# A two-layer graph attention block: score factors and LayerNorm kept in PSUM, bias rows moved, and layer 1's rounded features made by VectorE

## The chip, the cores and the metric

The kernel runs on all 8 cores of one Trainium2 chip. Each core computes 4 of the 32 graphs on its own, and nothing is exchanged. The metric is the device time of the slowest core, in microseconds.

## The reference

For each graph x is 256 nodes x 256 features, and `adj` is one 256 x 256 matrix that all graphs share.

```python
def _gat_heads(x, adj, W, a):                # W: [H,F,O], a: [H,2O]
    Wh = jnp.einsum('bnf,hfo->bhno', x, W)
    f1 = jnp.einsum('bhno,ho->bhn', Wh, a[:, :O])
    f2 = jnp.einsum('bhno,ho->bhn', Wh, a[:, O:])
    e = f1[:, :, :, None] + f2[:, :, None, :]
    e = jnp.where(e > 0, e, LEAKY_ALPHA * e)
    e = jnp.where(adj[None, None] > 0, e, NEG_INF)
    attn = jax.nn.softmax(e, axis=-1)
    return jnp.einsum('bhnm,bhmo->bhno', attn, Wh)
h = jax.nn.elu(_gat_heads(enc_inputs, adj, W_heads, a_heads))      # 4 heads
h = jnp.transpose(h, (0, 2, 1, 3)).reshape(B, N, -1)
out = jax.nn.elu(_gat_heads(h, adj, W_out[None], a_out[None])[:, 0])
y = jnp.maximum(out @ w1 + b1, 0.0) @ w2 + b2 + out
gnn = layernorm(y) * ln_gamma + ln_beta
x = layernorm(x + gnn)
```

## The kernel before

The code is written per engine: each engine has small functions, one per step, with its semaphore waits inside, and below them one long list of calls, which is the order in which that engine works. g is the graph (0 to 3), h the head, q or mc or c a half or quarter of a tile, and item(g, h) counts the 16 pairs of graph and head. The lists of the four engines differ, and they, with the table BANK that gives each PSUM result one of 8 banks, are laid out by hand.

To keep float32 accuracy, each operand of a matrix product is split into a rounded part (`_hi`, a copy with type float32r) and the remainder (`_lo`, a subtraction), and each product is three matmuls: hi x hi, hi x lo, lo x hi. Most of the work off TensorE is this splitting.

Layer 1, per graph: `project` (4 pieces of 6 matmuls of 512 columns) makes Wh, split by `project_hi` on ScalarE and `project_lo` on VectorE. `f_rows` makes f1 and f2 for all heads at once, from x and the products u of W and a (VectorE `u_heads`, then `u_split`). `f_split` and `factors` turn that into the operands L and R of `scores`, a matmul that writes e. Then per item: `leaky` (ScalarE), `logits` (VectorE: mask and row minimum), `exps` (ScalarE), `recip` (VectorE), `norm` (GpSimd), `transpose` (TensorE), `pt_hi` (ScalarE), `pt_lo` (VectorE), `attend` (12 matmuls of 256 columns), `w_exp` and `w_neg` (ScalarE), `elu` (VectorE), `h_hi` (ScalarE), `h_lo` (GpSimd; VectorE for the last item), and `project_out`, 6 matmuls per half that add up layer 2's features over the heads.

Layer 2, per graph: `f2_cols` (VectorE) makes two sums per node and copies each beside itself (line 903), `f2_rows` turns them into rows, `f2_split` and `factors2` make L2 and R2, and then the same steps with a 2 in their names, up to `attend_out`, `o_exp`, `o_neg`, `o_elu`, `o_hi`, `o_lo`. The feed-forward part is `ffn_in`, `g_hi`, `g_lo`, `ffn_out`. The first LayerNorm is `stats1`, `aggr1`, `rstd1` (GpSimd), `scale1`, `add_res`, which adds the input rows; the second is `stats2`, `aggr2`, `rstd2` (GpSimd), `shift` and `norm_out`, on ScalarE for graphs 0 to 2 and on VectorE for the last. SyncE (SP) issues the loads and the stores.

TensorE starts with 14 warm-up matmuls and four `a_rows`, products with a single row that copy `a_heads` to all partitions. `masks` and `bias_rows` run on GpSimd early (lines 315 and 322 to 324). The tile f_sp is in SBUF, as is ln, which shares its place with the raw loads of w1 and w2. A bank is given on when the function in `read_out` says that its last reader is done: for "r" that is `scale1`, for "f" `f_split`.

Of the kernel before, what the change touches and what calls it, by code (L numbers as in the profile page):

```python
# [1101 lines left out]
```

## Time and profile before

| | us |
|---|---|
| median of 3 runs | 137.43 |
| runs shown | 136.75, 137.43, 234.98 |
| the profiled execution, its time | 136.96 |
| its span, slowest core | 135.0 |
| spans of the 8 cores | 132.6 to 135.0 |
| busy: TensorE / VectorE / ScalarE / GpSimd | 120.8 / 110.4 / 99.7 / 82.2 |

One execution differs from the other two by nearly 100 us; it is left aside. The profile is of one execution, on its slowest core, and times within it count from the span's start. PE is TensorE's matmuls, PEld its weight loads, DVE VectorE, ACT ScalarE, POOL GpSimd and SP SyncE. Several lines call helpers: every rounding copy of ScalarE has line 577 and every split product line 405, so these are told apart by their tiles. Consecutive instructions of an engine overlap a little, so the time that a row of n instructions takes in the timeline is less than n durations.

### The profile page before, as it was taken

To read this page: it belongs to the slowest core of one execution; us is meant where nothing else is said; L and a number is where in the kernel's file an instruction comes from. 1 tells how busy PE (TensorE), PEld (TensorE's weight loads), DVE (VectorE), ACT (ScalarE), POOL (GpSimd) and SP (SyncE) were. 2 spreads that over 40 slices of the span, in tenths; PEclk is the share of its full clock that TensorE was granted. 3 is DMA by queue.
4 is the path that set the end of the run, shared out by engine and by line. 5 is a ranking of instruction groups with operands and counts; after the bars stand their busy time and mean duration, and the time that the engine had idled before them with its cause. 6 is when DMAs were issued, how large, how long until landed. Compare 5 with 4: busy or idle time off the path is not lost.

```text
span 134.9 us, 2631 instructions; the slowest of 8 cores (132.6 to 135.0 us)
## 1 busy us (share of the span) xinstructions
PE 120.8 (90%) x830; PEld 108.6 (81%) x830; DVE 110.4 (82%) x355; ACT 99.7 (74%) x234; POOL 82.2 (61%) x99
## 2 busy tenths in 40 slices
PE   6999999999999999999999989996999799858600
PEld 6534788888989999999999979996999799858500
DVE  6448939978988858999696978599989898999981
ACT  4351169999999999989999799976897448563310
POOL 5078962166098998284899782767461613756780
PEclk9999999999999999999999999999999999999975
DMA  4996986500200000000000000000000000102113
GB/s 130 146 262 204 302 208 153 156 5 2 78 0 0 5 0 2 0 7 0 0 0 2 5 0 0 0 0 0 5 0 0 2 5 0 39 0 78 39 39 117
DMA packets 3618, 6.71 MB, mean 50 GB/s; under 512 B 403, under 2 KB 1427, under 8 KB 3477
## 3 DMA queue, kind: packets, MB, share of 16 engines
q1 hardware_dynamic: 3604, 6.56, 18.1%
q8 instruction: 6, 0.10, 0.3%
q14 instruction: 6, 0.05, 0.1%
q10 hardware_dynamic: 2, 0.01, 0.0%
HBM read 5.52 MB, written 1.05 MB: 49 GB/s over the span
## 4 chain that ended last, share of the span: by engine, by line
PE 61%; DVE 18%; ACT 11%; issue 6%; POOL 1%; POOLq 0%; DVEq 0%; ACTq 0%
PE bank L405 37%; PE bank L478 6%; PE bank L413 5%; PE bank L452 4%; DVE raw_a L898 3%; PE bank L442 3%; PE bank L547 2%; ACT ht_hi L577 2%; DVE f2pad L903 2%; ACT raw_b L686 2%; ACT elu_w L647 2%; DVE raw_a L1008 2%; ACT att L629 2%; ACT pt_hi L577 1%; DVE raw_a L1000 1%
## 5 line engine op out<-in xcount | busy, mean ns | idle before, releaser
L345 POOL TENSOR_TENSOR ht_lo<-elu_w,ht_hi 128x512 fp32r<-128x512 f32 x15 | 19.4, 1294 | 10.1 <-ACT ht_hi L577 10.0
L331 POOL TENSOR_TENSOR att<-att,inv 128x512 f32<-128x512 f32 x16 | 16.6, 1042 | 12.0 <-DVE inv L868 12.0
L478 PE MATMUL bank<-wo_hi,ht_hi 128*128 128x256 f32 x64 | 18.4, 288 | 0.0
L405 PE MATMUL bank<-pt_hi,proj_hi 128*128 128x256 f32 x64 | 18.3, 286 | 0.0
L405 PE MATMUL bank<-pt_hi,proj_lo 128*128 128x256 f32 x64 | 18.1, 282 | 0.0
L405 PE MATMUL bank<-pt_lo,proj_hi 128*128 128x256 f32 x64 | 18.0, 282 | 0.0
L478 PE MATMUL bank<-wo_hi,ht_lo 128*128 128x256 f32 x64 | 17.9, 279 | 0.0
L478 PE MATMUL bank<-wo_lo,ht_hi 128*128 128x256 f32 x64 | 17.9, 279 | 0.0
L629 ACT ACTIVATE att<-att,negmax 128x256 f32<-128x256 f32 x32 | 16.0, 515 | 0.4 <-DVE negmax L860 0.4
L405 PE MATMUL bank<-wh_hi,xt_hi 128*128 128x512 f32 x32 | 13.9, 436 | 0.0
L577 ACT ACTIVATE proj_hi<-bank 128x512 fp32r<-128x512 f32 x16 | 9.5, 601 | 5.8 <-PE bank L405 5.7
L405 PE MATMUL bank<-wh_hi,xt_lo 128*128 128x512 f32 x32 | 13.5, 423 | 0.0
L405 PE MATMUL bank<-wh_lo,xt_hi 128*128 128x512 f32 x32 | 13.4, 420 | 0.0
L882 DVE SCALAR_TENSOR_TENSOR elu_w<-bank,elu_w 128x512 f32<-128x512 f32 x16 | 10.8, 683 | 2.9 <-ACT elu_w L655 2.8
L860 DVE CUSTOM_DVE_ANT_0 att<-bank,mask 128x256 f32<-128x256 f32 x32 | 12.0, 417 | 1.0 <-ACT bank L621 1.0
L405 PEld LDWEIGHTS bank<-pt_hi,proj_hi 128*128 128x128 f32 x64 | 12.1, 189 | 0.5 <-DVE pt_lo L874 0.2
L874 DVE TENSOR_TENSOR pt_lo<-bank,pt_hi 128x512 fp32r<-128x512 f32 x16 | 10.9, 681 | 1.9 <-ACT pt_hi L577 1.9
L577 ACT ACTIVATE pt_hi<-bank 128x512 fp32r<-128x512 f32 x20 | 11.9, 593 | 0.8 <-PE bank L502 0.5
L405 PEld LDWEIGHTS bank<-pt_hi,proj_lo 128*128 128x128 f32 x64 | 12.1, 189 | 0.1
L478 PEld LDWEIGHTS bank<-wo_hi,ht_lo 128*128 128x128 f32 x64 | 12.1, 188 | 0.0
L478 PEld LDWEIGHTS bank<-wo_hi,ht_hi 128*128 128x128 f32 x64 | 12.0, 188 | 0.0
L405 PEld LDWEIGHTS bank<-pt_lo,proj_hi 128*128 128x128 f32 x64 | 12.0, 188 | 0.0
(140 smaller groups left out, 400.2 us busy)
## 6 DMA issues: line engine op xcount, KB each, us to landing
x_buf<-in_x_t SPq DMA_DIRECT2D x4, 256.0 KB, 7.5
raw_a<-in_w_heads SPq DMA_DIRECT2D x4, 256.0 KB, 5.3
raw_b<-in_w_out SPq DMA_DIRECT2D x1, 1024.0 KB, 6.0
x_buf<-in_x_rows SPq DMA_DIRECT2D x4, 256.0 KB, 6.2
out_y<-raw_a SPq DMA_DIRECT2D x8, 128.0 KB, 1.9
raw_a<-in_w SPq DMA_DIRECT2D x1, 512.0 KB, 6.8
elu_w<-in_adj SPq DMA_DIRECT2D x1, 256.0 KB, 7.0
a_out_b<-in_a_out SPq DMA_DIRECT2D x1, 256.0 KB, 5.4
```

Of the source, the lines that this page charges most:

```text
L331: nc.gpsimd.tensor_tensor(att[:, s, :, :], att[:, s, :, :], inv[:, s, :].unsqueeze(2).broadcast_to([P, NC, N]), ALU.mult).then_inc(probs_d ...
L345: nc.gpsimd.tensor_tensor(flat(ht[1][:, s, :, :]), elu_w[:, (i - 1) % ELU_SLOTS, :], flat(ht[0][:, s, :, :]), ALU.subtract).then_inc(h_lo_ ...
L405: mm = nc.tensor.matmul(ps, lhs(a, i), rhs(b, i), start=(start and i == 0 and j == 0), stop=(last_stop and i == n - 1 and j == 2))
L413: nc.tensor.matmul(ps[:, :], ones_r[0:1, 0:P].bitcast(F32), a_heads_row[:, 2 * q * O:2 * (q + 1) * O], start=True, stop=True).then_inc(a_r ...
L442: mm = nc.tensor.matmul(ps[:, c * N:(c + 1) * N], L[:, c * P:(c + 1) * P], R[:, h, :], start=True, stop=True)
L452: mm = nc.tensor.transpose(ps[:, mc * N + c * P:mc * N + (c + 1) * P], att[:, (i - 1) % ATT_SLOTS, c, mc * P:(mc + 1) * P], ident[:, :])
L478: mm = nc.tensor.matmul(ps[:, 0:O], ht[s][:, slot, oc, mc * P:(mc + 1) * P], wo[t][:, k, :], start=(k == 0 and j == 0), stop=(k == KC - 1 ...
L577: return nc.scalar.activation(out_, in_, ACT.Copy)
L629: ins = nc.scalar.activation(att[:, s, c, :], att[:, s, c, :], ACT.Exp, scale=-1.0, bias=negmax[:, s, c:c + 1], accum_out=total[:, s, c:c ...
L860: ins = nc.vector.tensor_tensor_reduce(att[:, s, c, :], ps[:, c * N:(c + 1) * N], mask[:, c, :], -1.0, 3.0e38, ALU.add, ALU.min, negmax[:, ...
L874: nc.vector.tensor_tensor(flat(pt[1][:, s, :, :]), bank[BANK["t", g, h]][:, :], flat(pt[0][:, s, :, :]), ALU.subtract).then_inc(pt_lo_done, 1)
L882: nc.vector.scalar_tensor_tensor(out=elu_w[:, s, :], in0=bank[BANK["w", g, h]][:, :], scalar=0.0, in1=elu_w[:, s, :], op0=ALU.max, op1=ALU ...
```

## The change

Parts that the diff shows, by engine:

- `f_split`, `f2_split` write the second half of their own PSUM bank in place of an SBUF tile, and `factors`, `factors2` read it there. The bank is held until the factors are made.
- `scale1` and `add_res` work in place in the PSUM bank of "r", `stats2` and `norm_out` read it there, and `norm_out` writes ln in SBUF. The bank is held until `norm_out` is done.
- `h_hi` moves from ScalarE to VectorE, the line 903 copy from VectorE to ScalarE (`f2_twins`), `masks` from GpSimd to VectorE, `u_split` from VectorE to ScalarE (`u_hi`) and GpSimd (`u_lo`).
- The load of the bias rows b12 moves behind the wait for the weights in SP's queue, into another place, and `bias_rows` moves into the middle of GpSimd's list. `w_exp` no longer waits for it; the first `f2_cols` does.
- `keep_warm`: three matmuls behind each `a_rows`.
- BANK and the five lists are laid out anew. All six `norm_out` of ScalarE now stand behind `g_hi(3)`.

```diff
-        f_sp = sb("f_sp", [P, N], F32R)
-        f2_sp_t = sb("f2_sp_t", [FCOLS, N], F32R)
+        b12_hi = rt[0][0:2, 1, :, :].rearrange("p c n -> p (c n)")
-        raw_b12 = elu_w[0:2, 1, :]
-        b12_hi = elu_w[0:2, 2, :].bitcast(F32R)
+        raw_b12 = raw_a[0:2, late:late + 2 * O]
...
             if kind == "r":
-                return scaled, NC * at[0] + at[1] + 1
-            return {"f": f_sp_done, "f2": f2_sp_done, "z2": logits2_done, "t2": pt2_lo_done, "o": o_elu_done,
+                return ln2_out(*at)
+            return {"f": lr_done, "f2": lr2_done, "z2": logits2_done, "t2": pt2_lo_done, "o": o_elu_done,
...
-            sp.dma_start(raw_b12, b12.partition_broadcast(2)).then_inc(b12_loaded, 16)
             sp.wait_ge(a_ready, H)
             sp.dma_start(raw_wo, w_out).then_inc(wo_loaded, 16)
...
             sp.wait_ge(u_done, 4)
+            sp.dma_start(raw_b12, b12.partition_broadcast(2)).then_inc(b12_loaded, 16)
...
+            def u_lo():
+                pool.wait_ge(u_hi_done, 1)
...
+                for c in range(FC):
+                    for e in range(2):
+                        ins = nc.gpsimd.tensor_tensor(lo[:, c, :, :, e], u_sum[:, c, :, :], hi[:, c, :, :, e],
+                                                      ALU.subtract)
+                ins.then_inc(u_made, 1)
...
+            wheads_lo(1), wheads_lo(2), wheads_lo(3), xt_lo(1), u_lo(), xt_lo(2), wout_lo(0), norm(0, 0), norm(0, 1)
...
+            h_lo(0, 2), norm(1, 3), h_lo(0, 3), bias_rows(), norm(2, 0), h_lo(1, 0), norm(2, 1), h_lo(1, 1)
...
+            def keep_warm():
+                for _ in range(3):
+                    nc.tensor.matmul(bank[BANK["wh", 0, 0]][:, 0:N], ones_r[:, 0:P], ones_r[:, :], start=True, stop=True)
...
+            a_rows(0), keep_warm(), a_rows(1), keep_warm(), a_rows(2), keep_warm(), a_rows(3), keep_warm()
+            project(0, 0), project(0, 1), project(0, 2), project(0, 3), f_rows(0), project(1, 0), project(1, 1)
+            f_rows(1), scores(0, 0), scores(0, 1), scores(0, 2), project(1, 2), scores(0, 3), project(1, 3), f_rows(2)
+            project(2, 0), scores(1, 0), transpose(0, 0), scores(1, 1), scores(1, 2), project(2, 1), transpose(0, 1)
...
+            ffn_in(2), ffn_out(2, 0), ffn_out(2, 1), ffn_in(3), ffn_out(3, 0), ffn_out(3, 1)
...
+            def u_hi():
+                act.wait_ge(u_done, 4)
...
+                        ins = copy(hi[:, c, :, :, e], u_sum[:, c, :, :])
+                ins.then_inc(u_hi_done, 1)
...
-                if i == 2:
-                    act.wait_ge(bias_made, 1)
...
+            def f2_twins(g, mc):
+                act.wait_ge(f2_sums_done, NC * g + mc + 1)
+                cols = f2pad[:, g % 2, mc, 0:FCOLS].rearrange("p (j e) -> p j e", e=2)
+                copy(cols[:, :, 1], cols[:, :, 0]).then_inc(f2_cols_done, 1)
...
             def norm_out(g, c):
                 act.wait_ge(shift2_done, NC * g + c + 1)
-                nc.scalar.activation(ln[:, g % 2, c, :], ln[:, g % 2, c, :], ACT.Identity, scale=rs2[:, g, c:c + 1],
+                if g == 0:
+                    act.wait_ge(w12_lo_done, 1)
+                if g >= 2:
+                    act.wait_ge(stored[g % 2][c], 16 * (g // 2))
+                nc.scalar.activation(ln[:, g % 2, c, :], bank[BANK["r", g, c]][:, 0:O], ACT.Identity, scale=rs2[:, g, c:c + 1],
...
+            project_hi(0, 1), u_hi(), project_hi(0, 2), project_hi(0, 3), f_hi_(0), xt_hi(2), wout_hi(0), wout_hi(1)
+            project_hi(1, 0), project_hi(1, 1), f_hi_(1), leaky(0, 0), leaky(0, 1), leaky(0, 2), exps(0, 0)
+            project_hi(1, 2), leaky(0, 3), exps(0, 1), project_hi(1, 3), f_hi_(2), xt_hi(3), exps(0, 2), pt_hi(0, 0)
...
+            o_exp(2), o_neg(2), pt2_hi(3), o_hi(2), o_exp(3), g_hi(2), o_neg(3), o_hi(3), g_hi(3), norm_out(0, 0)
+            norm_out(0, 1), norm_out(1, 0), norm_out(1, 1), norm_out(2, 0), norm_out(2, 1)
...
-                else:
-                    dve.wait_ge(lr_done, g)
-                nc.vector.scalar_tensor_tensor(out=f_sp[:, :], in0=f_hi[:, :], scalar=row_w[:, 2:3],
-                                               in1=bank[BANK["f", g]][:, 0:N], op0=ALU.mult,
-                                               op1=ALU.add).then_inc(f_sp_done, 1)
+                ps = bank[BANK["f", g]]
+                nc.vector.scalar_tensor_tensor(out=ps[:, N:2 * N], in0=f_hi[:, :], scalar=row_w[:, 2:3],
+                                               in1=ps[:, 0:N], op0=ALU.mult, op1=ALU.add).then_inc(f_sp_done, 1)
...
+                f_sp = bank[BANK["f", g]][:, N:2 * N]
...
+            def h_hi(g, h):
+                i = item(g, h)
+                dve.wait_ge(w_elu_done, i)
...
+                nc.vector.tensor_copy(flat(ht[0][:, (i - 1) % HT_SLOTS, :, :]),
+                                      elu_w[:, (i - 1) % ELU_SLOTS, :]).then_inc(h_hi_done, 1)
...
-                dve.wait_ge(f2_sums_done, n + 1)
-                nc.vector.tensor_copy(cols[:, :, 1], cols[:, :, 0]).then_inc(f2_cols_done, 1)
...
-                nc.vector.scalar_tensor_tensor(out=ln[:, g % 2, c, :], in0=ln[:, g % 2, c, :],
+                ps = bank[BANK["r", g, c]]
+                nc.vector.scalar_tensor_tensor(out=ps[:, 0:O], in0=ps[:, 0:O],
                                                scalar=rs1[:, g, c:c + 1], in1=x_buf[:, g, c * O:(c + 1) * O],
...
+            project_lo(0, 1), masks(), project_lo(0, 2), f_split(0), project_lo(0, 3), factors(0), project_lo(1, 0)
+            project_lo(1, 1), logits(0, 0), f_split(1), logits(0, 1), factors(1), recip(0, 0), logits(0, 2)
...
```

## Rows read from the trace of the kernel before

**Rows 1.** Table by stretches: us, busy us (x instructions) per engine, clock, DMA.
```profile
8.34:11.49 3.15, 3.15 (x8) 2.48 (x8) 3.15 (x19) 0.93 (x2) 2.35 (x2) 0.50 0.98 295
18.69:21.09 2.40, 0.02 (x2) 0.04 (x1) 2.40 (x4) 0.27 (x1) 1.45 (x2) 1.00 0.83 91
21.09:25.17 4.08, 4.08 (x16) 3.50 (x16) 2.30 (x10) 3.58 (x11) 0.00 (x0) 0.58 0.58 184
34.26:76.00 41.74, 41.74 (x326) 39.98 (x326) 35.09 (x107) 41.34 (x107) 31.77 (x26) 1.00 0.03 8
76.00:101.00 25.00, 23.44 (x192) 22.64 (x191) 20.88 (x59) 21.34 (x50) 15.53 (x13) 1.00 0.01 1
101.00:127.30 26.30, 22.67 (x185) 21.44 (x183) 24.95 (x80) 14.29 (x31) 12.75 (x27) 1.00 0.06 21
```

**Rows 2.** Waits of TensorE: engine line, releaser, total us, times, longest.
```profile
PE bank L442 <- DVE R L845: 2.4, 1, 2.4
...
PE bank L486 <- DVE f2pad L903: 2.4, 3, 1.1
```

**Rows 3.** Timeline, 12 to 28 us: start, us, engine, instruction, count.
```profile
12.26 0.08 DVE L788 DVE_READ_ACCUMULATOR2_ANT u_sum<- 128x1 f32 x1
...
15.99 1.57 POOL L323 TENSOR_SCALAR elu_w<-elu_w,row_w 2x512 fp32r<-2x512 f32 x1
...
16.98 3.96 DVE L845 TENSOR_SCALAR R<-f_sp,row_h 128x256 fp32r<-128x256 f32 x4
...
17.64 1.27 POOL L324 TENSOR_TENSOR b12r<-elu_w 2x512 fp32r<-2x512 f32 x1
...
18.89 1.25 POOL L299 TENSOR_TENSOR xt_lo<-x_buf,xt_hi 128x512 fp32r<-128x512 f32 x1
...
21.59 1.56 ACT L621 ACTIVATE bank<-bank 128x512 f32<-128x512 f32 x3 [2.64 <-PE bank L442]
...
25.61 1.37 DVE L845 TENSOR_SCALAR R<-f_sp,row_h 128x256 fp32r<-128x256 f32 x4
...
27.73 1.26 DVE L824 TENSOR_TENSOR proj_lo<-bank,proj_hi 128x512 fp32r<-128x512 f32 x2
```

**Rows 4.** Chain that ended last, single pieces: start, us, what.
```profile
28.71 0.44 PE bank L452 x4
...
31.45 2.81 PE bank L405 x18
...
52.81 2.81 PE bank L478 x24
...
70.32 1.08 ACT att L629 x4
```

**Rows 5.** Instructions by line and form: busy us, mean ns, idle before.
```profile
L345 POOL TENSOR_TENSOR ht_lo<-elu_w,ht_hi 128x512 fp32r<-128x512 f32 x15 | 19.4, 1293 | 10.1 <-ACT ht_hi L577 10.0
...
L331 POOL TENSOR_TENSOR att<-att,inv 128x512 f32<-128x512 f32 x16 | 16.6, 1041 | 16.1 <-DVE inv L868 16.1
...
L577 ACT ACTIVATE ht_hi<-elu_w 128x512 fp32r<-128x512 f32 x16 | 9.9, 627 | 0.7 <-DVE elu_w L882 0.7
...
L621 ACT ACTIVATE bank<-bank 128x512 f32<-128x512 f32 x16 | 9.4, 597 | 2.6 <-PE bank L442 2.6
...
L923 DVE TENSOR_SCALAR L<-f_sp_t,row_w 4x256 fp32r<-4x256 f32 x4 | 3.4, 859 | 0.0
...
L903 DVE COPY f2pad<-f2pad 128x2 f32<-128x2 f32 x8 | 3.3, 417 | 0.3
...
L577 ACT ACTIVATE f_hi_t<-bank 4x256 fp32r<-4x256 f32 x4 | 1.5, 364 | 1.3 <-PE bank L486 1.3
...
L950 DVE TENSOR_TENSOR ht_lo<-elu_w,ht_hi 128x512 fp32r<-128x512 f32 x1 | 1.4, 1364 | 0.5 <-ACT ht_hi L577 0.5
...
L811 DVE CAST w_hi<-raw_a 128x1024 fp32r<-128x1024 f32 x1 | 0.7, 677 | 0.0
```

**Rows 6.** Line 903's instructions: ns min/median/max, first and last start.
```profile
L903 DVE COPY f2pad<-f2pad x8: 168/335/1290, 57.5 to 106.5; 128x2 f32<-128x2 f32 x8
```

More of the change, by code:

```diff
@@ L556, in _ @@
-            attend(0, 3), transpose(1, 1), f_rows(3), project(3, 0), attend(1, 0), scores(2, 1), attend(1, 1)
-            project_out(0, 0, 0), transpose(1, 2), project_out(0, 0, 1), project_out(0, 1, 0), scores(2, 2)
-            project_out(0, 0, 2), scores(2, 3), project_out(0, 1, 1), project_out(0, 1, 2), project_out(0, 1, 3)
-            project_out(0, 0, 3), transpose(1, 3), project(3, 1), attend(1, 2), project(3, 2), f2_rows(0)
-            scores(3, 0), transpose(2, 0), attend(1, 3), transpose(2, 1), scores(3, 1), project_out(1, 1, 0)
@@ new lines, in _ @@
+            project(2, 0), scores(1, 0), transpose(0, 0), scores(1, 1), scores(1, 2), project(2, 1), transpose(0, 1)
+            attend(0, 0), transpose(0, 2), scores(1, 3), attend(0, 1), project(2, 2), transpose(0, 3), attend(0, 2)
+            project(2, 3), scores(2, 0), attend(0, 3), transpose(1, 0), scores(2, 1), f_rows(3), transpose(1, 1)
+            project(3, 0), project_out(0, 0, 0), attend(1, 0), attend(1, 1), transpose(1, 2), project_out(0, 0, 1)
+            scores(2, 2), project_out(0, 1, 0), project_out(0, 1, 1), scores(2, 3), project_out(0, 1, 2)
@@ new lines, in _ @@
+            project_out(0, 1, 3), attend(1, 2), transpose(1, 3), project_out(0, 0, 2), project_out(0, 0, 3)
+            scores(3, 0), project(3, 1), transpose(2, 0), project_out(1, 1, 0), attend(1, 3), project(3, 2)
+            project_out(1, 1, 1), scores(3, 1), transpose(2, 1), attend(2, 0), transpose(2, 2), scores(3, 2)
+            project_out(1, 0, 0), project_out(1, 1, 2), project_out(1, 0, 1), project_out(1, 0, 2), transpose(2, 3)
+            f2_rows(0), project(3, 3), transpose(3, 0), attend(2, 1), project_out(1, 0, 3), scores(3, 3), scores2(0)
@@ L891, in f2_cols @@
                     dve.wait_ge(wh_lo_pool, 3)
+                    dve.wait_ge(bias_made, 1)
                 else:
-                    dve.wait_ge(f2_cols_done, n)
+                    dve.wait_ge(f2_sums_done, n)
                 if g >= 2 and mc == 0:
@@ L1034, in _ @@
-            logits(1, 1), pt_lo(0, 1), project_lo(1, 3), factors(2), recip(0, 3), recip(1, 0), pt_lo(0, 2)
-            logits(1, 2), elu(0, 0), elu(0, 1), project_lo(2, 0), pt_lo(0, 3), recip(1, 1), project_lo(2, 1)
-            logits(1, 3), pt_lo(1, 0), elu(0, 2), f_split(3), project_lo(2, 2), recip(1, 2), pt_lo(1, 1)
-            project_lo(2, 3), recip(1, 3), logits(2, 0), elu(0, 3), logits(2, 1), project_lo(3, 0), pt_lo(1, 2)
-            elu(1, 0), logits(2, 2), elu(1, 1), factors(3), recip(2, 0), f2_cols(0, 0), recip(2, 1), f2_cols(0, 1)
@@ L1039, in _ @@
-            logits(2, 3), pt_lo(1, 3), project_lo(3, 1), w12_hi(), recip(2, 2), f2_split(0), v_lo(0, 0), pt_lo(2, 0)
-            elu(1, 2), v_lo(0, 1), pt_lo(2, 1), elu(1, 3), logits(3, 0), recip(2, 3), logits(3, 1), pt_lo(2, 2)
-            elu(2, 0), project_lo(3, 2), logits(3, 2), recip(3, 0), elu(2, 1), pt_lo(2, 3), factors2(0), logits(3, 3)
-            f2_cols(1, 0), recip(3, 1), elu(2, 2), f2_cols(1, 1), pt_lo(3, 0), recip(3, 2), logits2(0), f2_split(1)
-            v_lo(1, 0), factors2(1), pt_lo(3, 1), elu(2, 3), recip(3, 3), recip2(0), elu(3, 0), logits2(1)
@@ L1044, in _ @@
-            pt_lo(3, 2), project_lo(3, 3), elu(3, 1), pt2_lo(0), recip2(1), f2_cols(2, 0), v_lo(1, 1), f2_cols(2, 1)
-            elu(3, 2), pt_lo(3, 3), f2_split(2), o_elu(0), pt2_lo(1), factors2(2), elu(3, 3), v_lo(2, 0), h_lo(3, 3)
-            logits2(2), v_lo(2, 1), o_elu(1), g_lo(0), recip2(2), f2_cols(3, 0), f2_cols(3, 1), v_lo(3, 0)
-            stats1(0, 0), aggr1(0, 0), f2_split(3), scale1(0, 0), factors2(3), add_res(0, 0), pt2_lo(2), v_lo(3, 1)
-            logits2(3), stats2(0, 0), g_lo(1), recip2(3), aggr2(0, 0), norm2(3), stats1(0, 1), o_elu(2), aggr1(0, 1)
@@ new lines, in _ @@
+            recip(0, 1), project_lo(1, 2), project_lo(1, 3), logits(0, 3), recip(0, 2), f_split(2), pt_lo(0, 0)
+            logits(1, 0), logits(1, 1), pt_lo(0, 1), w12_hi(), logits(1, 2), recip(0, 3), elu(0, 0), pt_lo(0, 2)
+            factors(2), project_lo(2, 0), recip(1, 0), pt_lo(0, 3), logits(1, 3), h_hi(0, 0), recip(1, 1), elu(0, 1)
+            project_lo(2, 1), elu(0, 2), logits(2, 0), recip(1, 2), h_hi(0, 1), h_hi(0, 2), pt_lo(1, 0)
+            project_lo(2, 2), pt_lo(1, 1), elu(0, 3), logits(2, 1), project_lo(2, 3), recip(1, 3), recip(2, 0)
@@ new lines, in _ @@
+            h_hi(0, 3), project_lo(3, 0), f_split(3), logits(2, 2), pt_lo(1, 2), factors(3), elu(1, 0), h_hi(1, 0)
+            pt_lo(1, 3), recip(2, 1), logits(2, 3), f2_cols(0, 0), elu(1, 1), h_hi(1, 1), recip(2, 2)
+            project_lo(3, 1), f2_cols(0, 1), pt_lo(2, 0), logits(3, 0), v_lo(0, 0), elu(1, 2), elu(1, 3), h_hi(1, 2)
+            logits(3, 1), h_hi(1, 3), pt_lo(2, 1), recip(2, 3), logits(3, 2), recip(3, 0), pt_lo(2, 2), v_lo(0, 1)
+            project_lo(3, 2), elu(2, 0), pt_lo(2, 3), recip(3, 1), f2_split(0), project_lo(3, 3), factors2(0)
@@ new lines, in _ @@
+            h_hi(2, 0), f2_cols(1, 0), pt_lo(3, 0), recip(3, 2), logits2(0), elu(2, 1), logits(3, 3), f2_cols(1, 1)
+            h_hi(2, 1), pt_lo(3, 1), recip2(0), elu(2, 2), h_hi(2, 2), recip(3, 3), f2_split(1), pt_lo(3, 2)
+            elu(2, 3), factors2(1), h_hi(2, 3), elu(3, 0), elu(3, 1), v_lo(1, 0), logits2(1), h_hi(3, 0), elu(3, 2)
+            recip2(1), f2_cols(2, 0), pt2_lo(0), h_hi(3, 1), pt_lo(3, 3), f2_cols(2, 1), h_hi(3, 2), pt2_lo(1)
+            v_lo(1, 1), o_elu(0), f2_split(2), factors2(2), elu(3, 3), logits2(2), h_hi(3, 3), h_lo(3, 3), o_elu(1)
```

161 lines of the change are left out of this document (66 added, 95 removed), and 30 rows, old and new, of the table BANK.

## Prediction

> **What bounds the kernel now.** I read the page first: TensorE is busy for 90% of the span, VectorE for 82%, ScalarE for 74%. A share over the whole span says little, so the next view is a table by stretches, cut where the chain of waits changes hands [rows 1]. The reader is to see four stages. Up to 25 us TensorE starts up: it runs at 1.2 GHz (granted clock 0.50) from 8.34 to 11.49, right behind the one-row products, idles from 18.69 to 21.09, and runs the next 4 us at a granted clock of 0.58. From 34 to 76 it has no gap, ScalarE is full as well (41.34 of 41.74 us) and VectorE has room (35.09). From 76 to 101 TensorE loses 1.56 us. From 101 to 127.3 it loses 3.63, and VectorE is the full one (24.95 of 26.30). Behind that only the last LayerNorms and stores run, up to 135.0.
>
> The third view is TensorE's waits [rows 2]: 2.4 us once, for R (line 845), and 2.4 in three waits for the tiny copy of line 903. The fourth, the timeline around the first [rows 3], shows why. Four instructions that write R take 3.96 us from 16.98, while GpSimd runs lines 323, 324 and 299 end to end; four of the same at 25.61, where GpSimd has nothing, take 1.37. So a VectorE instruction that reads and writes SBUF is held up while GpSimd works: 2.6 us there, which is TensorE's idle gap, and the slow clock comes behind it.
>
> **The change, part by part.** The sum is made against the profiled execution: span 135.0, time 136.96, so 1.96 us lie around the span. The median of the runs shown, 137.43, is 0.47 more. About 2% (2.75 us) is what a measurement of this kernel can tell from no change.
>
> *Start.* keep_warm adds 12 matmuls of 256 columns, 0.117 each (24 take 2.81 [rows 4]), so the first projection starts 1.4 later, at 9.75. Six projection matmuls take 1.40 (18 with an attend take 2.81 [rows 4]); if the clock holds, 24 take 5.6, to 15.3. The sums of u are ready at 12.34 [rows 3], 0.3 later with keep_warm; their rounding goes to ScalarE (four tiny copies, at most 0.364 each, as the 4x256 copy [rows 5]) and GpSimd (four tiny subtractions, below the same), done at about 15. So f_rows(0) follows at 15.3 without waiting, 6 x 0.117 = 0.7. f_hi ends at 16.5, f_split at 17, project_lo(0,3) at 17.6. factors(0) now reads PSUM: five instructions at the unhindered 1.37/4 = 0.34 [rows 3] end at 19.4. TensorE meanwhile has project(1,0), project(1,1) and f_rows(1), to 19.6; there is no gap, and no slow stretch behind one. After it ScalarE is the next bound: between f_hi(0) and pt_lo(0,0) its new order has 11 instructions of 512 columns, 2.1 us of w_out casts, two f_hi (0.8) and three exps (1.08 each [rows 4]). At 0.52 per 512 columns (three take 1.56 [rows 3]) that ends at 28.3, at 0.597 [rows 5] at 29.2; with pt_lo (0.63) and one attend (1.41) attend(0,0) ends at 30.3 to 31.3, and later if a wait comes between. Now it ends at 34.26 [rows 4]. The gain is then between 2.5 (with a wait) and 4.0; I take **-3.3**.
>
> *h_hi on VectorE.* ScalarE loses 16 x 0.627 = 9.9 us [rows 5], VectorE gets 16 copies. No row shows this shape there. Line 811 casts twice the columns in 0.677 [rows 5]; half the columns come to about 0.41, or 0.35 of queue time. Added to it is the hold-up of rows 3. Below: nothing. Above: a whole GpSimd instruction (1.041 for norm, 1.293 for h_lo [rows 5]); line 950, held up in this way, takes 1.364. Between lie the exposed instructions of the same stretch: line 923 has a mean of 0.859 where an unhindered one takes 0.34, line 903 a mean of 0.417 with a least of 0.168 [rows 5, 6], so 0.5 and 0.25 on top. I take +0.35, hence 0.70 per copy.
>
> What this does depends on VectorE's room, so I add up its new order against TensorE's in three parts, with 0.63 for an instruction of 512 columns (two take 1.26 [rows 3]), 0.34 for one of 256, 0.1 for a reciprocal. From pt_lo(0,1) to pt_lo(1,3): 16 of 512, w12_hi, 21 of 256 and 6 reciprocals make 18.5, and 5 copies; TensorE in the same part has 6 attends of 1.41, 4 projections, 9 project_out of 0.70, 6 transposes of 0.44 [rows 4] and 1.9 of scores and f_rows, 24.7. To factors2(0): 11, 17 and 5 make 13.2, and 3 copies; TensorE 13.9. To h_lo(3,3): 15, 24 and 4 make 18.1, and 8 copies; TensorE 25.3. At 0.70 per copy VectorE has 22.0, 15.3 and 23.7. Only the second exceeds TensorE's: **+1.4**. The third is 94% full; it loses the hold-ups of lines 903 and 923 and gets a fuller queue in return, so I leave its gaps of 1.56 us [rows 1] as they are: 0.
>
> The Trainium skill ("SBUF — State Buffer", section "Who interferes with whom") speaks against this part: a VectorE copy from SBUF to SBUF takes the port pair that GpSimd uses, and whichever comes second is blocked for the whole instruction. Rows 3 agree: R is held as long as GpSimd's lines follow one another. By the rule, with GpSimd busy for 71% of 34 to 101 us, a copy that comes at random waits 0.71 times half of 1.2, so 0.43 instead of 0.35, and the sum would be 0.2 higher.
>
> *f2 twins, PSUM factors of layer 2.* The copy of line 903 (3.3 us in all [rows 5]) becomes 8 tiny copies on ScalarE, 0 to 0.364 each, in a queue that lost 9.9. factors2 reads PSUM, so its 0.859 falls towards 0.34. TensorE's 2.4 us for line 903 [rows 2] may go, or become waits for ScalarE's queue. In the last stage VectorE is the full engine [rows 1] and two of the copies stand in it: I take **-0.7**, bounds 0 and -2.4.
>
> *Costed at nothing.* masks on VectorE (0.5, with a hold-up 1.8) stands where VectorE waits for ScalarE ahead of f_split(0). bias_rows (2.84 us in lines 323 and 324 [rows 3], and a cast) moves into GpSimd's middle, busy for 31.77 of 41.74 [rows 1]; norm(2,0) and h_lo(1,0) queue behind it and f2_cols(0,0) waits for it; without that cover it costs up to 3.4 once. The b12 load leaves SP's queue ahead of w_out and returns ahead of a_out, w12 and gamma_beta: each starts up to 0.7 later and is used 10 us later. LayerNorm in PSUM keeps its count of instructions; a write to PSUM is seen on ScalarE only (0.597 at line 621, below the 0.627 into SBUF [rows 5]), so no price, bounds -0.06 and +0.06 for 24 instructions. The six norm_out on ScalarE now stand behind g_hi(3), 6 x 0.6; they run while the last two rows go through LayerNorm, over 7 us. r(3,1) waits for the first of them, 0.6, which runs beside g_lo(3), 0.63. f banks are held 1.7 longer, by the factors.
>
> *Sum.* -3.3 + 1.4 + 0 - 0.7 = -2.6; 136.96 - 2.6 = **134.3**, 2.3% under the median.
>
> **The rivals.** *VectorE becomes the bound* (slower). If each copy waits through one norm, 0.35 + 1.05 = 1.4, VectorE's three parts are 25.5, 17.4 and 29.3 against 24.7, 13.9 and 25.3: 0.8 + 3.5 + 4.0 in place of 1.4, so 134.3 + 6.9 = 141.2. From 1.1 per copy (2.6 and 1.6 over in the last two parts) the gain is used up; from 1.35 it is over 2% slower. For it: the 2.6 us of rows 3, and line 950. Against it: h_lo needs h_hi, so GpSimd often stands idle when the copy comes (10.0 us of waiting [rows 5]), and the means on top are 0.25 and 0.5. The skill's rule of the blocked port, at its full length, gives this rival.
>
> *The start gains little.* The clock falls in spite of keep_warm. The projections then lose about 1.4 of the 3.15 us at 0.50 [rows 1], the chain behind is as late, and one more wait of this size in it gives 135.7 to 137. For it: the clock falls behind the one-row products now. Against it: the gap at 19 us goes whatever the clock was at 9.
>
> *No new stall.* The copies find GpSimd idle (0.35 each; second part 14.3, 0.4 over), the ramp gains 4.0, the gaps of 1.56 vanish: 136.96 - 4.0 + 0.4 - 1.56 - 0.7 = 131.1. For it: ScalarE was full from 34 to 76. Against it: VectorE at 90% or more in the last two parts.
>
> **How the numbers follow.** The forecast has 0.43, with its own range 132.9 to 135.7; VectorE as the bound 0.20, of which 0.03 stays within 2%; the small start 0.19; no new stall 0.18. Faster by over 2% (under 134.7): 0.18 and 0.31 of the forecast, 0.49. Within 2%: 0.12 of the forecast, 0.19 and 0.03, 0.34. Slower (over 140.2): 0.17. With a tenth left out at each end the range is 131.3 to 141.0.
>
> **What would show it.** Right: no gap at 18 to 21 us, a granted clock near 1 from 10 us on, R's four instructions in 1.4, h_hi copies with a mean under 0.9, ScalarE under 85% from 34 to 76. Wrong: h_hi copies over 1.3 with TensorE waiting for ht_lo or pt_lo; waits for f2pad that now end on ScalarE; an ending in which norm_out on ScalarE or SP's stores come after VectorE's last instruction.

## The result and the profile after

| | before | after |
|---|---|---|
| median, us | 137.13 | 140.56 |
| runs, us | 136.75 to 137.43 | 140.38 to 140.93 |
| the profiled execution, its time | 136.96 | 140.5 |
| its span, slowest core | 135.0 | 138.7 |

The ratio is 1.0263 (95% interval 1.022 to 1.0306): the change made the kernel slower by 3.4 us between these medians and 3.6 by the ratio, where 2.6 us of gain were forecast. One execution of before, 234.98, was disturbed: it counts in the median of 137.13 (136.83 without it) as it does in the 137.43 ahead of the prediction, and such executions are left out of every ratio and of the medians further down.

The chain of waits of the changed kernel shows the beginning (start, us, what; line 556 is the warm-up, 417 `a_rows`, 423 `keep_warm`, 409 the split products, 451 `scores`).

```profile
1.19 3.37 PE bank L556 x14
...
4.60 2.07 PE bank L417 x2
6.67 0.94 PE bank L423 x3
7.61 2.00 PE bank L417 x2
...
16.43 8.42 PE bank L409 x30
...
26.82 1.82 DVE R L851 x4
...
28.78 0.48 PE bank L451 x2
...
38.29 1.43 PE bank L409 x12
```

Each one-row product takes two instructions, 2.00 us, and each `keep_warm` 0.94, so 0.31 per matmul where 0.117 was forecast. The first projection starts at 16.43, against 8.34 before [rows 1], and the first `scores` at 28.78 against 21.09. The last line is attend(0,0): it ends at 39.72, against 34.26 [rows 4]. The table by stretches of this core (us, then busy us and instructions of PE, PEld, DVE, ACT, POOL, granted clock, DMA share, GB/s) shows the rest.

```profile
4.60:16.43 11.83, 11.83 (x21) 5.14 (x22) 4.52 (x23) 2.82 (x5) 5.00 (x4) 1.00 0.52 147
16.43:20.90 4.47, 4.47 (x11) 3.43 (x11) 2.73 (x13) 0.60 (x1) 0.00 (x0) 1.00 0.87 265
...
36.77:76.00 39.23, 39.23 (x298) 37.30 (x297) 37.94 (x113) 36.79 (x100) 29.30 (x26) 1.00 0.03 8
76.00:101.00 25.00, 24.71 (x207) 24.34 (x206) 21.37 (x64) 18.93 (x49) 16.85 (x14) 1.00 0.01 2
101.00:130.10 29.10, 25.47 (x209) 24.28 (x207) 26.08 (x81) 14.87 (x35) 16.26 (x29) 1.00 0.02 6
```

The 11 matmuls of the second row all have 512 columns and start 0.43 us apart; behind 20.9 such a matmul follows the one before it by 0.23. On core 3 of the kernel before they start 0.43 apart too, from 8.93 to 11.07, where the granted clock is 0.50 [rows 1]. So the durations are those of the 1.2 GHz level, though the clock column says 1.00 here. They are so from the first product on, 2.07 us for two instructions: on this core the clock had not risen when `keep_warm` ran. From 36.77 to 76 TensorE has no gap, from 76 to 101 it loses 0.29 us where it lost 1.56 [rows 1], and in the last stage 3.63, as before. So the loss lies ahead of the end of attend(0,0), which is 5.46 later; from there to the end of the span the changed kernel takes 138.7 - 39.72 = 98.98 us and the kernel before 135.0 - 34.26 = 100.74, so 1.76 come back.

TensorE's waits (line, releaser: us, times, longest) and the instructions by line and form (busy us, mean ns, idle before them) of the changed kernel:

```profile
PE bank L546 <- DVE rt_lo L995: 3.0, 2, 1.5
...
PE bank L451 <- DVE R L851: 0.5, 1, 0.5
```
```profile
L897 DVE CAST ht_hi<-elu_w 128x512 fp32r<-128x512 f32 x16 | 9.2, 581 | 0.1
...
L937 DVE TENSOR_SCALAR L<-bank,row_w 4x256 fp32r<-4x256 f32 x4 | 2.1, 528 | 0.0
...
L586 ACT ACTIVATE f2pad<-f2pad 128x2 f32<-128x2 f32 x8 | 1.6, 200 | 2.9 <-DVE f2pad L914 2.9
```

The waits for f2pad [rows 2] are gone, and R's first wait has fallen from 2.4 to 0.5. The copies h_hi have a mean of 0.581 us; their least, median and greatest are in this row of the view of line 897:

```profile
L897 DVE CAST ht_hi<-elu_w x16: 404/424/1255, 46.5 to 104.3; 128x512 fp32r<-128x512 f32 x16
```

### The profile page after: what moved, and what is told of

Read it like the earlier page. It is cut to its first block, busy times and chain, and to the rows that moved or that the text cites. A ratio compares the mean times of both kernels' runs of the same rounds, so it can differ in the third digit from the quotient of the medians.

```text
span 138.7 us, 2650 instructions; the slowest of 8 cores (134.3 to 138.7 us)
## 1 busy us (share of the span) xinstructions
PE 125.2 (90%) x842; PEld 111.2 (80%) x842; DVE 113.8 (82%) x356; ACT 92.5 (67%) x230; POOL 80.7 (58%) x102
## 4 chain that ended last, share of the span: by engine, by line
PE 70%; DVE 13%; ACT 6%; POOL 4%; issue 3%; POOLq 0%; ACTq 0%; DVEq 0%
PE bank L409 36%; PE bank L487 12%; PE bank L417 6%; PE bank L461 4%; PE bank L423 3%; DVE R L851 3%; PE bank L556 2%; PE bank L451 2%; PE bank L546 1%; ACT raw_b L700 1%; ACT elu_w L664 1%; PE bank L511 1%; DVE rt_lo L995 1%; POOL ht_lo L349 1%; ACT rt_hi L743 1%
## 5 line engine op out<-in xcount | busy, mean ns | idle before, releaser
L586 ACT ACTIVATE pt_hi<-bank 128x512 fp32r<-128x512 f32 x20 | 11.7, 591 | 3.4 <-PE bank L461 1.6
L831 DVE TENSOR_TENSOR proj_lo<-bank,proj_hi 128x512 fp32r<-128x512 f32 x16 | 10.8, 683 | 3.4 <-ACT proj_hi L586 3.4
L487 PEld LDWEIGHTS bank<-wo_lo,ht_hi 128*128 128x128 f32 x64 | 12.0, 188 | 0.0
```

Of the source, the lines that this page charges most:

```text
L487: mm = nc.tensor.matmul(ps[:, 0:O], ht[s][:, slot, oc, mc * P:(mc + 1) * P], wo[t][:, k, :], start=(k == 0 and j == 0), stop=(k == KC - 1 ...
L586: return nc.scalar.activation(out_, in_, ACT.Copy)
L831: nc.vector.tensor_tensor(proj[1][:, g % 2, mc, cols], bank[BANK["wh", g, q]][:, :], proj[0][:, g % 2, mc, cols], ALU.subtract).then_inc(p ...
```

## The experiments

The theory after reading the two traces (A): `keep_warm` costs the 3 to 4 us, and the rest of the change is worth a little. The rival (B): the load moved onto VectorE, or the late first factors, cost it.

**keep_warm, taken out and put in alone.** The first kernel is the changed one without it, the second the kernel before with it.

```diff
-            a_rows(0), keep_warm(), a_rows(1), keep_warm(), a_rows(2), keep_warm(), a_rows(3), keep_warm()
+            a_rows(0), a_rows(1), a_rows(2), a_rows(3)
```

> The changed kernel without its 12 keep_warm matmuls, nothing else changed. Theory A (keep_warm is the loss): on the profiled core the one-row products and the added matmuls last from 4.60 to 16.43, 11.8 us, where the kernel before has 3.8 on its profiled core and 7.2 (4.59 to 11.78) on the four cores whose products are slow; without the added matmuls the first projection starts near 11.8 at the latest, and the time falls by about 4.6, to about 136, under the kernel before. Theory B (the copies on VectorE are the loss, my own rival): the middle of the kernel stays bound, a later start is made up for there, and the time falls by 1.4 at most, to 139 or more.

> The kernel before with three keep_warm matmuls behind each one-row product, nothing else changed. Theory A: the same 4 to 5 us appear here, 141 to 142. Theory B: 12 matmuls cost 1.4 at full clock, and TensorE's gap at 19 us takes up part of it: 137 to 138.5.

Measured: 136.50 us without it, ratio to before 0.9951 (0.993 to 0.9973), and 140.48 with it alone, ratio 1.0234 (1.0206 to 1.0263). So `keep_warm` costs 140.56 - 136.50 = 4.06 us in the changed kernel and 140.48 - 137.11 (before, on the same chip) = 3.37 in the kernel before. All the rest of the change together is worth 137.11 - 136.50 = 0.6 us.

**Where the start's expected gain was.** The forecast read it off core 3 of the kernel before, the profiled one. The spans of five of its cores, then all of core 2's waits, then its one-row products and core 3's (line 413):

```profile
core 1: 134.8 us, clock 0.982
core 2: 134.9 us, clock 0.978
core 3: 135.0 us, clock 0.960
...
core 6: 134.7 us, clock 0.979
core 7: 134.9 us, clock 0.980
```
```profile
PE bank L486 <- DVE f2pad L903: 2.4, 3, 1.1
PE bank L537 <- DVE rt_lo L981: 2.0, 2, 1.5
PE bank L547 <- DVE ones_r L760: 1.2, 1, 1.2
PE bank L405 <- DVE pt_lo L970: 0.5, 1, 0.5
```
```profile
4.59 7.19 PE L413 MATMUL bank<-raw_b,ones_r 1*128 1x512 f32 x8
...
4.59 3.82 PE L413 MATMUL bank<-raw_b,ones_r 1*128 1x512 f32 x8
```

On core 2, and on 1, 6 and 7, the four products take 7.19 us; the first projection starts at 11.7, and nothing waits for R. On core 3 they take 3.82. Cores of the first kind are called late here, the others early. These four late cores end within 0.3 us of core 3. Had core 3's gap gone, the slowest core would have been 0.1 us faster. The late cores of the changed order wait elsewhere; this is core 6 of e1_no_keep_warm (timeline; line 581 is every rounding copy of ScalarE, 307 `u_lo`, 801 the sums u, 446 `scores`):

```profile
14.69 0.08 DVE L801 DVE_READ_ACCUMULATOR2_ANT u_sum<- 128x1 f32 x1
...
17.25 0.60 ACT L581 ACTIVATE proj_hi<-bank 128x512 fp32r<-128x512 f32 x1 [1.96 <-PE bank L409]
...
17.74 0.49 ACT L581 ACTIVATE u_in_hi<-u_sum 128x8 fp32r<-128x8 f32 x4
...
18.31 0.87 POOL L307 TENSOR_TENSOR u_in_lo<-u_sum,u_in_hi 128x8 fp32r<-128x8 f32 x4 [5.48 <-ACT u_in_hi L581]
...
22.87 1.89 DVE L846 TENSOR_SCALAR R<-bank,row_h 128x256 fp32r<-128x256 f32 x4
...
24.91 0.36 PE L446 MATMUL bank<-R,L 128*128 128x256 f32 x1 [0.45 <-DVE R L846]
```

The sums are ready at 14.77, but their rounding stands behind `project_hi(0,1)`, which waits for TensorE until 17.25. `scores(0,0)` comes at 24.91; core 2 of before has it at 22.30. The next run undoes that (lines cut to the calls that move).

```diff
-            project(0, 2), project(0, 3), f_rows(0), project(1, 0)
+            project(0, 2), f_rows(0), project(0, 3), project(1, 0)
-            project_hi(0, 1), u_hi(), project_hi(0, 2), project_hi(0, 3), f_hi_(0)
+            u_hi(), project_hi(0, 1), project_hi(0, 2), f_hi_(0), project_hi(0, 3)
-            f_split(0), project_lo(0, 3), factors(0)
+            f_split(0), factors(0), project_lo(0, 3)
```

> After without keep_warm, with the first factors as early as the kernel before has them: f_rows(0) ahead of project(0,3) on TensorE, u_hi ahead of project_hi(0,1) and f_hi_(0) ahead of project_hi(0,3) on ScalarE, factors(0) ahead of project_lo(0,3) on VectorE. In e1_no_keep_warm (136.5 us) the cores that set the time have u_hi at 17.74 though the sums were ready at 14.8, f_rows(0) at 20.09, R done at 24.8 and scores(0,0) at 24.91, with a gap of 0.45; the kernel before has scores(0,0) at 22.5 on such cores. Theory A (what the new order puts ahead of the first factors is where the expected gain of the start went): scores(0,0) at 22.5 to 23.5, attend(0,0) ends 1 to 2 earlier, time 134.8 to 135.8. Rival B (ScalarE's queue between the first scores and the first attend sets that end, whatever the factors do): 136.2 to 136.8.

Measured: 136.16 us, ratio 0.9945 (0.9926 to 0.9963), just under the lower edge of B's range and, by the intervals, not told from e1_no_keep_warm; `scores(0,0)` came at 23.4 to 24.0 on its late cores, so only half of A's step. Its cores tell more than its time:

```profile
core 2: 129.6 us, clock 0.979
...
core 7: 134.1 us, clock 0.978
```
```profile
4.60 3.86 PE L417 MATMUL bank<-raw_b,ones_r 1*128 1x512 f32 x8
19.76 0.88 PE L446 MATMUL bank<-R,L 128*128 128x256 f32 x6
...
29.37 0.36 PE L409 MATMUL bank<-pt_hi,proj_hi 128*128 128x256 f32 x1
```

On core 2 (second fence) the four products take 3.86 us, the first `scores` come at 19.76 and the first attend at 29.37, so that with the 1.41 us of the forecast it ends at 30.8. That is the forecast's start (19.6, and 30.3 to 31.3), and the core ends at 129.6. But core 7 has 7.19 and 134.1, and the slowest core is the metric. One more edit to this kernel, `recip(0,0)` ahead of `factors(1)`, was meant for the 0.69 us that TensorE waits for the first `norm` (line cut likewise):

```diff
-            logits(0, 1), factors(1), recip(0, 0), logits(0, 2)
+            logits(0, 1), recip(0, 0), factors(1), logits(0, 2)
```

> e8_factors_early (136.2 us) with recip(0,0) ahead of factors(1) on VectorE; nothing else. In e8 exps(0,0) end by about 26.95 us, but the reciprocal runs at 28.93, behind the five factor instructions from PSUM (26.67 to 29.02), norm(0,0) starts at 29.17 after GpSimd has waited 4.19, and TensorE waits 0.69 for it at the first transpose. Theory A (these 0.69 us lie on the path): the gap goes, factors(1) come 0.3 to 0.4 later, time 135.4 to 136.0. Rival B (scores(1,0), which needs factors(1) and stands ahead of the transpose, is late instead; or ScalarE's queue sets the first attend): 136.0 to 136.6, a wait for R or pt_lo in the gap's place.

Measured: 136.43 us, ratio 0.9961 (0.9949 to 0.9974). The wait went from TensorE's list, and no time came back, as B had it; no wait for R or pt_lo took its place, but from `scores(0,0)` to the first attend core 7 takes 9.7 us (24.04 to 33.76) where it took 9.6 in e8 (23.43 to 33.04).

**The one-row products and the clock.** If the late cores were merely not warm, more warm-up matmuls would make all of them early. The edit is WARM_UP, 14 to 20 or 28, in e8, in the kernel before and in the changed one.

> e8_factors_early (136.2 us) with 20 warm-up matmuls in place of 14; nothing else. In every run so far the four one-row products take 3.8 to 4.2 us on some cores and 7.19 on others, and the cores with 7.19 have the longest spans (e8: 133.2 to 134.1 against 129.6 to 133.0). Theory A (these cores are still at the slow clock when the one-row products start, and a longer run of full matmuls ahead of them brings all to the fast one): four one-row products near 3.8 to 4.2 on all cores, first projection at 9.5 to 10.5, longest span 131.5 to 133, time 133.5 to 135. Rival B (the one-row products themselves slow the clock on some cores, whatever ran before): still 7.19 on some cores, now 0.7 to 1.4 later, time 136.9 to 137.6.

> e8_factors_early with 28 warm-up matmuls in place of 14. Theory A: 14 more full matmuls cost 14 x 0.117 = 1.6 us at the fast clock, the one-row products take 3.8 to 4.2 on all cores, first projection at 10 to 11: span 132 to 134, time 134 to 136, above e9 where 20 were enough already, below it where not. Rival B: 7.19 on some cores, first projection at 13.4 or later, time 137.5 to 139.

> The kernel before with 20 warm-up matmuls in place of 14; nothing else. Its cores with 7.19 us of one-row products had spans of 134.7 to 134.9 and no wait for R, those with 3.8 to 4.1 had 132.6 to 135.0 and waits for R of 0.3 to 2.4: an early start runs into the wait for R. Theory A: all cores start early and wait for R (2 us or so), span 133 to 135.5, time 135.5 to 137.5, so that the warm-up is worth less here than in e9, and the change without keep_warm shows the gain of the start that the forecast expected of it. Rival B (the longer warm-up does nothing for the one-row products): 137.6 to 138.5.

> The changed kernel (140.6 us) with 20 warm-up matmuls in place of 14; nothing else. Theory A (keep_warm would hold a clock that is already up, it only comes too early, on cores still at the slow clock): one-row products near 1.0 each on all cores and matmuls of keep_warm at 0.12, first projection at 11 to 12, time 135.5 to 137.5. Rival B (three full matmuls between one-row products hold nothing, the clock falls by the third product as on four cores of the changed kernel): products at 1.0, 1.0, 2.0, 2.0, first projection at 13.5 to 14.5 or later, time 138.5 to 141.5.

Measured: 136.53 (ratio 0.9951, 0.9919 to 0.9984), 136.12 (0.9945, 0.9925 to 0.9964), 137.37 (1.0041, 1.0022 to 1.0061) and 140.99 (1.0296, 1.0264 to 1.0328). With 20, seven cores of e9 and six of e11 have products of 3.8 to 4.9 us, and one and two still 7.19, which end last (134.5, and 135.4 twice). With 28 no core has 7.19, but the products start at up to 7.5 and take up to 5.15, so that projections start at 9.75 to 11.8 and no time is won over e8. A longer warm-up does make cores early, as A had it, but it takes as long as it gives. The changed kernel with 20 is the sharpest test of `keep_warm` (core 3, timeline):

```profile
5.81 1.12 PE L417 MATMUL bank<-raw_b,ones_r 1*128 1x512 f32 x2
6.86 0.62 PE L423 MATMUL bank<-ones_r 128*128 128x256 f32 x3
7.41 1.12 PE L417 MATMUL bank<-raw_b,ones_r 1*128 1x512 f32 x2
8.46 0.61 PE L423 MATMUL bank<-ones_r 128*128 128x256 f32 x3
9.00 2.07 PE L417 MATMUL bank<-raw_b,ones_r 1*128 1x512 f32 x2
```

The first two products run at the fast level (1.12), the third at the slow one (2.07), though three full matmuls stand between; the granted clock of this core is 0.99 from 5.81 to 9.00 and 0.50 from 9.00 to 14.75. Six of the eight cores do about this (the third takes 1.62 to 2.07), the other two are slow from the first. On early cores of e9 and e11, without `keep_warm`, all four products took 3.8 to 4.9, so near 1.0 each. The changed kernel with 14 has both kinds as well: cores 0, 2, 3 and 6 are slow from the first product, and on 1, 4, 5 and 7 the clock was up and fell at the third, which starts at 7.75 to 8.10. Core 4 from its first product on, with the granted clock, 0.63, third from the end:

```profile
4.60:16.43 11.83, 11.83 (x27) 6.22 (x28) 7.02 (x34) 3.15 (x6) 4.99 (x4) 0.63 0.71 192
```

B holds: the matmuls of `keep_warm` hold no clock, and with them the third and fourth product come in a slow stretch.

Splitting the one-row products, two ahead of the first projection and two behind, does no better:

```diff
-            a_rows(0), a_rows(1), a_rows(2), a_rows(3)
-            project(0, 0), project(0, 1)
+            a_rows(0), a_rows(1), project(0, 0), a_rows(2), a_rows(3)
+            project(0, 1)
```

> After without keep_warm, and the first projection put between the second and the third one-row product on TensorE. e1_no_keep_warm had 136.5 us, with four one-row products in a row that took 7.19 us on the slow cores (first projection at 11.8) and the sums of u ready at 14.8. Theory A (the start is bound by what must follow u: rounding behind project_hi(0,1), f_rows(0) behind four projections): the projections start earlier by two one-row products (1.9 to 3.6 us), the sums of u come later by one projection (1.4 to 2.6), f_rows(0) stands behind all of it in both, so it comes no later and the time is 135.5 to 136.5. Rival B (TensorE's clock: a one-row product between projections sets the clock back and every projection behind it is at 1.2 GHz): 24 projection matmuls at 0.43 in place of 0.23 us for longer, 138 or more.

Measured: 140.38 us, ratio 1.0246 (1.0214 to 1.0277), as B had it. The products of its slowest core, 3:

```profile
4.60 3.78 PE L417 MATMUL bank<-raw_b,ones_r 1*128 1x512 f32 x4
...
12.92 3.78 PE L417 MATMUL bank<-raw_b,ones_r 1*128 1x512 f32 x4
```

Its projections start 0.43 apart from 10.09 until 22.3, where core 6 of e1_no_keep_warm has that from 11.72 to 17.4. A wait of 1.7 us for GpSimd's `wh_lo` stands ahead of the first. But B's cause is not shown: on this core the first two products were slow already, so the clock was not set back but rose later, and on core 4 it was up for the first two (2.30) and fell within the first projection, at 8.7, ahead of the other two.

**The factors in PSUM.** In e1_no_keep_warm the split results go back into SBUF tiles; banks and orders stay.

```diff
-                nc.vector.scalar_tensor_tensor(out=ps[:, N:2 * N], in0=f_hi[:, :], scalar=row_w[:, 2:3],
+                nc.vector.scalar_tensor_tensor(out=f_sp_t[:, :], in0=f_hi[:, :], scalar=row_w[:, 2:3],
...
-                f_sp = bank[BANK["f", g]][:, N:2 * N]
+                f_sp = f_sp_t[:, :]
```

> After without keep_warm, with the score factors of both layers back in SBUF (f_split and f2_split write the two SBUF tiles of the kernel before, factors and factors2 read them; banks and orders stay). e1_no_keep_warm has 136.5 us, there each of the four R instructions from PSUM takes 0.45 to 0.47. Theory A (from PSUM an instruction is 0.1 longer but is never held up): R(0) is held up by GpSimd's w_out subtraction (2.4 us long in e1) and takes 2 to 4 us in place of 1.89; factors2 go from about 0.53 to a mean near 0.86 as before; 136.8 to 138.5. Rival B (hold-ups are rare with the new GpSimd order and the shorter SBUF instruction wins): 20 instructions x 0.1 us on VectorE come back, 135.8 to 136.5.

Measured: 140.69 us, ratio 1.0288 (1.0266 to 1.0311): 4.2 us more than with PSUM, beyond what either theory had. Timeline of its slowest core (lines 848 and 850 are L and R, 448 `scores`):

```profile
21.22 1.30 POOL L299 TENSOR_TENSOR xt_lo<-x_buf,xt_hi 128x512 fp32r<-128x512 f32 x1 [2.55 <-ACT xt_hi L583]
21.65 1.01 DVE L848 TENSOR_SCALAR L<-f_sp_t,row_w 128x256 fp32r<-128x256 f32 x1
22.48 2.42 POOL L316 TENSOR_TENSOR wo_lo<-raw_b,wo_hi 128x1024 fp32r<-128x1024 f32 x1
22.59 3.42 DVE L850 TENSOR_SCALAR R<-f_sp_t,row_h 128x256 fp32r<-128x256 f32 x4
26.16 1.59 PE L448 MATMUL bank<-R,L 128*128 128x256 f32 x6 [2.47 <-DVE R L850]
...
30.73 1.38 DVE L850 TENSOR_SCALAR R<-f_sp_t,row_h 128x256 fp32r<-128x256 f32 x4
```

L ends with GpSimd's subtraction, R is held through the next one, TensorE waits 2.47 us, and its first `scores` (1.59 where 0.95 is usual) run slow. Four later R, with GpSimd idle, take 1.38. From PSUM, on core 6 of e1_no_keep_warm above, four R take 1.89 although GpSimd's subtraction of w_out runs beside them from 23.24 to 25.64. Of the 4.2 us, 2.0 are this wait (2.47, against 0.45 there) and 1.1 a later one for R; behind them the granted clock is 0.57 from 26 to 30 us, and how the rest divides is not shown. This is the mechanism of [rows 3], now on late cores too. Layer 2's factors, though, took 0.398 and 0.396 from SBUF here, against 0.859 in the kernel before [rows 5]: in the new order nothing holds them up. The Trainium skill ("SBUF — State Buffer", section "Who interferes with whom") says that VectorE's copies, casts and `tensor_scalar` can enter modes that take the port pair shared with GpSimd, and that whoever issues first then holds it for the whole instruction. L and R are of the kind `tensor_scalar`, and this timeline agrees: four R take 3.42 us beside GpSimd's subtraction and 1.38 without it.

**h_hi, moved alone and moved back.** In the kernel before, the copies go to VectorE, each one call behind its `elu`; in e1_no_keep_warm they go back to ScalarE.

```diff
-            w_neg(0, 0), leaky(1, 3), w_neg(0, 1), project_hi(2, 0), project_hi(2, 1), h_hi(0, 0), pt_hi(0, 3)
+            w_exp(0, 1), w_neg(0, 0), leaky(1, 3), w_neg(0, 1), project_hi(2, 0), project_hi(2, 1), pt_hi(0, 3)
...
-            logits(1, 2), elu(0, 0), elu(0, 1), project_lo(2, 0), pt_lo(0, 3), recip(1, 1), project_lo(2, 1)
+            pt_lo(0, 2), logits(1, 2), elu(0, 0), elu(0, 1), h_hi(0, 0), project_lo(2, 0), h_hi(0, 1), pt_lo(0, 3)
```

> The kernel before, with one part of the change alone: the 16 copies h_hi on VectorE, each one call behind its elu, ScalarE's copies taken out; nothing else. The kernel before has 137.1 us. Theory A (a VectorE copy is about 0.58 us, as in the changed kernel, and is held up for a whole GpSimd instruction only seldom; ScalarE, full from 34 to 76 us, gets 9.9 us of room): the part from 34 to 76 shrinks or stays and VectorE's full part behind 101 us grows by up to 5 x 0.5, in all 135.5 to 138. Rival B (VectorE becomes the bound): 1.4 us per copy, over 140, with TensorE waiting for pt_lo, ht_lo or proj_lo. The forecast's own step was +1.4, that is 138.5.

> The changed kernel without keep_warm and with the 16 h_hi copies back on ScalarE, each at the place in ScalarE's list that corresponds to its place on VectorE. Theory A: in the changed kernel TensorE has no gap from 35 to 77 us and 0.3 us to 101, so where the copies are does not set the end: within 1.5 of the run without keep_warm, rather slower, as ScalarE is full again. Theory B: 3 us or more under it.

Measured: 142.30 (ratio 1.0393, 1.0378 to 1.0409) and 147.03 (1.074, 1.0688 to 1.0791). Either way costs: 142.30 - 136.93 (before, on the same chip) = 5.4 us, and 147.03 - 136.50 = 10.5. Each prices the move in an order that was not made for it, and neither tells the engine from the order: in the second ScalarE waits 7.2 us for `elu`, in the first VectorE's queue holds up what TensorE needs. The first kernel by stretches, one of its waits, and its copies:

```profile
34.26:76.00 41.74, 39.98 (x301) 37.18 (x299) 39.49 (x108) 35.52 (x89) 30.33 (x24) 1.00 0.02 7
76.00:101.00 25.00, 22.02 (x165) 21.06 (x164) 21.02 (x63) 16.50 (x43) 15.23 (x13) 0.93 0.01 2
```
```profile
PE bank L486 <- DVE f2pad L902: 3.4, 3, 1.8
```
```profile
L881 DVE CAST ht_hi<-elu_w x16: 405/425/2310, 39.1 to 105.5; 128x512 fp32r<-128x512 f32 x16
```

TensorE loses 1.76 us from 34.26 to 76, where it lost nothing, and 2.98 from 76 to 101, where it lost 1.56 [rows 1]; the wait for f2pad grew from 2.4 to 3.4. The median copy is the changed kernel's, 0.425, but its mean is 0.775, and one took 2.31. An order made for h_hi on ScalarE with all else changed wasn't tried. The PSUM factors alone in the kernel before (e4_before_psum_factors) have no time: when its f banks are held until the factors are made, with its bank table and orders, the engines wait for each other without end.

## Why the prediction was wrong

**The step that failed** is the first of *Start*: "keep_warm adds 12 matmuls of 256 columns, 0.117 each", with "if the clock holds" behind it. It was worth +1.4 and measured +4.06. There was no fast clock to hold on the cores that end last: on core 2 TensorE ran at the slow level until 20.9, a matmul of `keep_warm` took 0.31, and the products between them 2.00. On the early cores the clock was up and fell all the same. The first projection came at 16.43 and not at 9.75. Of these 6.7 us, 2.4 are the 12 matmuls (3.76 for 1.4), 3.4 are the late core's products (7.19 without `keep_warm`, where the forecast has core 3's 3.82), and 0.9 are the same products taking 8.07 with matmuls between them. Only the first and the last belong to `keep_warm`; the projections behind are slow on late cores without it too (core 6 of e1_no_keep_warm, until 17.4). The rival "the start gains little" had the clock falling in spite of `keep_warm`, as it does on early cores, but charged it 1.4 us of slow projections and not the stretch of products and added matmuls; at the measured price it would have been the slower case. That 140.56 still lies under the range's end of 141.0 is luck: the range reaches so far for VectorE as the bound, which did not come.

**The gain of 3.3** was read off one core. The gap for R was real and its cause right (e7_factors_in_sbuf brings it back), but four of eight cores did not have it and were as long. The page could have told: its busy times ahead of the prediction, 120.8 us for TensorE, are those of core 7, a late core that waits for no R, while the rows are those of core 3, where TensorE is busy for 118.5. Without `keep_warm` the `scores` of late cores came later than before, since `u_split` had moved behind `project_hi(0,1)`, "done at about 15" by the forecast and at 19.2 on core 6, and since a factor instruction from PSUM takes 0.45 (four R in 1.82) and not 0.34; how much each is worth in time is not shown, as e8_factors_early takes the first away and is no faster beyond the intervals. Only early cores gain as forecast (core 2 of e8_factors_early).

**h_hi on VectorE**, +1.4, cost nothing that TensorE shows: no gap from 36.77 to 76. The copy was mis-sized: 0.70 of queue time forecast, 0.581 measured from start to end. Unhindered it is 0.424 (forecast 0.41); the hold-ups add 0.16 in the mean, not 0.35, and the greatest copy took 1.255. The forecast's estimate from the Trainium skill's blocked port (section above) was 0.43 in the mean; here the measurement decides. The copies did not come at random: GpSimd waited for them ten times, 7.4 us in all, and so was idle for many. "VectorE becomes the bound" is out for this order. In e6_before_h_hi_dve VectorE does hold TensorE up, with copies of 0.775 in the mean and not the 1.4 of that rival.

**f2 twins and PSUM factors of layer 2**, -0.7: the 2.4 us of waits are gone as hoped, and a twin takes 0.200 on ScalarE. Factors2 fell from 0.859 [rows 5] to 0.528, but by the new order, since from SBUF they take 0.398 there. **The gaps from 76 to 101**, left at 1.56, fell to 0.29: better than forecast. **LayerNorm in PSUM, masks and bias rows** show no wait of TensorE.

**The sum**, on the slowest cores' spans. Without `keep_warm` (core 6 of e1_no_keep_warm) attend(0,0) ends at 35.85, 1.59 later than before:

```profile
34.42 1.43 PE bank L409 x12
```

So *Start*, forecast at -3.3, is 39.72 - 34.26 = +5.46: 3.87 for `keep_warm` and 1.59 for the new order. Everything behind it, forecast at +1.4 - 0.7 = +0.7, is -1.76 (-1.59 without `keep_warm`: 135.0 - 35.85 = 99.15 against 100.74). Together that is +3.7, the 138.7 - 135.0 of the spans. In times, `keep_warm` is +4.06 and the rest -0.6. How the -1.76 divide among the other parts of the change no run shows. Of the prediction's own additions, 136.96 - 2.6 is 134.36, printed as 134.3, and TensorE's first part makes 24.9 and not 24.7; nothing hangs on either.

**The signs.** No gap at 18 to 21 us and a mean of h_hi under 0.9 came true. So did a granted clock near 1 from 10 us on, and it misled: the column says 1.00 on late cores whatever the level. R took 1.82 and not 1.4, and ScalarE was busy for 94% (36.79 of 39.23 us), not under 85%.

The fastest versions measured are e8_factors_early, without `keep_warm` and with the first factors ahead of the fourth projection (136.16 us, 0.55% under before), and e10_early_warm28, as fast (136.12); e1_no_keep_warm, 0.49% under before, is within the intervals.

## What to carry to other kernels

Look at the start of every core before pricing a gap: a stall of the slowest core is worth only the distance to the next core that does not have it, here 0.1 us. Filler matmuls between short products are not free insurance: here they held no clock that was up and raised none that was down. Price them at the slow level with the products they delay, and try them alone. Factors that VectorE reads from PSUM cost 0.1 us more each here, but GpSimd no longer decided when they ended.

## What was not expected of the hardware

The same four products take 3.8 to 4.2 us on some cores and 7.19 on others of one run, behind the same 14 matmuls, and which cores these are changes from profile to profile; why a core is late is open. On late cores the clock column says 1.00 where durations are double (0.43 us from one 512-column matmul to the next, and 0.23 later); there only durations tell the level.
